# ALiBi bias carried in rows of q and k, with short matmuls for the near blocks, and an earlier third q and k

## The edit

The bias inside a tile is made of blocks of 32 tokens. The distance from a token to the edge of its block, times the slope in three bfloat16 parts, becomes 42 rows of q and k (7 block boundaries by 6, in place of 6 rows). What is left inside the 32 by 32 blocks is added by four bfloat16 matmuls per unit with 96 contraction rows and 64 columns (two heads by 32), each with its own stationary block `near_ints[:, x, a, :]`, in place of two float32r matmuls of 256 columns. The rows go into q and k with 39 transfers of SyncE's queue, spread over the blocks of the first FFN. Their integers and slopes are made on chip by GpSimd, VectorE and ScalarE during the dense stage; the 32 ScalarE and 32 VectorE instructions for `near_hi` and `near_lo` are gone, as are the distance tables read from memory.

In attention's first batch the third batch's q and k matmuls now stand before its values, VectorE rotates in slot 9 instead of 11, the copies of its parts stand in ScalarE's slots 12 and 14 instead of 13 and 15, and the fourth batch's LayerNorm stands behind them in slot 15 instead of 13.

```diff
@@ -62,6 +62,8 @@
 S1_ROWS = S2_ROWS - 2
 VW = 32
 RING = 3
+LW = 32
+LB, LQ, LP = N // LW - 1, P // LW, 3 * LW
 
 CQ, CK, CV, CP, CR, CEND = 0, 128, 256, 384, 512, 520
 
@@ -114,10 +116,10 @@
     return range(first[n], first[n + 1]) if 16 <= n < 28 else range(0)
 
 
-def near_parts(n):
-
-    per = [2, 2, 2, 2, 1, 1] + [2] * 11
-    return range(sum(per[:n]), sum(per[:n + 1])) if n < len(per) else range(0)
+def bias_rows(n):
+
+    first = [0, 2, 4, 6, 8, 9, 10, 11, 12, 13] + [13 + (26 * j + 20) // 21 for j in range(1, 22)] + [13 * RING]
+    return range(first[n], first[n + 1])
 
 
@@ -448,24 +454,11 @@
             def between_blocks(n):
 
                 if n == 0:
-                    sp.wait_ge(wu_lo_done, 1)
-                    sp.dma_start(far_v, far).then_inc(far_landed, 16)
-                if 1 <= n <= RING:
-                    i = n - 1
-                    if i == 0:
-                        sp.wait_ge(zero_done, 2 * RING)
-                    sp.dma_start(qs[i][FAR:FAR + 3, :, :], ones_rows[0:3]).then_inc(rows_landed, 16)
-                    sp.dma_start(ks[i][FAR + 3:FAR + 6, :, :], ones_rows[3:6]).then_inc(rows_landed, 16)
-                    sp.dma_start(ks[i][S1_ROWS:S2_ROWS, :, :], ones_rows[6:8]).then_inc(rows_landed, 16)
-                if n == 4:
-                    sp.wait_ge(far_step, 5)
-                    sp.dma_start(d_far.rearrange("l s h n -> h l s n"), far_l).then_inc(far_out, 16)
-                if 5 <= n < 5 + RING:
-                    i = n - 5
-                    if i == 0:
-                        sp.wait_ge(far_out, 16)
-                    sp.dma_start(ks[i][FAR:FAR + 3, :, :], d_far[:, 0]).then_inc(rows_landed, 16)
-                    sp.dma_start(qs[i][FAR + 3:FAR + 6, :, :], d_far[:, 1]).then_inc(rows_landed, 16)
+                    sp.wait_ge(zero_done, 2 * RING)
+                    sp.wait_ge(ints_done, 8)
+                    sp.wait_ge(row_slopes_done, H)
+                for j in bias_rows(n):
+                    bias_row(j // 13, j % 13)
                 if 10 <= n < 15:
                     stack_level(0, (0, 0, 0, 1, 1)[n - 10], (0, 1, 2, 0, 1)[n - 10])
                 if n == 15:
@@ -474,6 +467,24 @@
                     stack_level(1, (0, 0, 0, 1, 1)[n - 20], (0, 1, 2, 0, 1)[n - 20])
                 if n == 25:
                     stack_level(1, 2, 0)
+
+            def bias_row(i, j):
+
+                if j == 12:
+                    sp.dma_start(ks[i][S1_ROWS:S2_ROWS, :, :], ones_rows[6:8]).then_inc(rows_landed[min(i, 1)], 16)
+                    return
+                part, to = j // 2 % 3, FAR + j // 2
+                q_to, k_to = [x[i][to:to + SPREAD * (LB - 1) + 1:SPREAD, :, :] for x in (qs, ks)]
+                if j < 6:
+                    if j % 2:
+                        sp.dma_start(k_to, row_slopes[LW * part + LB + 1:LW * part + 2 * LB + 1]).then_inc(rows_landed[min(i, 1)], 16)
+                    else:
+                        sp.dma_start(q_to, row_ints[0:LB, 0, None, :].broadcast_to([LB, H, N])).then_inc(rows_landed[min(i, 1)], 16)
+                else:
+                    if j % 2:
+                        sp.dma_start(k_to, row_ints[0:LB, 1, None, :].broadcast_to([LB, H, N])).then_inc(rows_landed[min(i, 1)], 16)
+                    else:
+                        sp.dma_start(q_to, row_slopes[LW * part:LW * part + LB]).then_inc(rows_landed[min(i, 1)], 16)
 
             def pairs(r, b):
                 return yp[r][b * 2 * N:(b + 1) * 2 * N, :].rearrange("(k t p) d -> p k t d", k=2, p=P)
...
+            def slope_parts():
+
+                pool.wait_ge(slope_done, 1)
+                nc.gpsimd.tensor_copy(slope_b[:, :], slope8[0:LP, :]).then_inc(part_step, 1)
+                pool.wait_ge(part_step, 1)
+                nc.gpsimd.tensor_copy(slope_part[:, :], slope_b[:, :]).then_inc(part_step, 1)
+                for p in (1, 2):
+                    for k, at in enumerate([slice(LW * x, LW * x + LW) for x in range(p, 3)]):
+                        first = 2 + 3 * k if p == 1 else 8
+                        pool.wait_ge(part_step, first)
+                        nc.gpsimd.tensor_tensor(slope_rest[at, :], (slope8 if p == 1 else slope_rest)[at, :], slope_part[at, :],
+                                                ALU.subtract).then_inc(part_step, 1)
+                        pool.wait_ge(part_step, first + 1)
+                        nc.gpsimd.tensor_copy(slope_b[at, :], slope_rest[at, :]).then_inc(part_step, 1)
+                        pool.wait_ge(part_step, first + 2)
+                        nc.gpsimd.tensor_copy(slope_part[at, :], slope_b[at, :]).then_inc(part_step, 1)
+                pool.wait_ge(part_step, 11)
+
             for c in range(4):
                 rstd_of(0, c, 4 * c, 4)
+                if c == 2:
+                    places()
             pool.wait_ge(ids_landed, 32)
             add_ffn_bias(0, 0)
-            pool.wait_ge(const_landed, 16 * 3)
+            pool.wait_ge(const_landed, 16)
             nc.gpsimd.tensor_scalar(slope8[:, :], slope8[:, :], 8.0, None, ALU.mult).then_inc(slope_done, 1)
+            slope_parts()
             pool.wait_ge(numbered, 3)
             for c in range(1, 4):
                 scatter(0, c, lambda t, k: xn1[:, t - DT, k, :], scat1)
@@ -688,11 +736,11 @@
                     scatter2(b - 2)
                 if b == B - 1:
                     zero_scatter(1)
-                if b == 0:
-                    rstd_of(1, 3, 6, TB)
                 if b + 2 < B:
                     for step in range(3):
                         split_qk(b + 2, step)
+                if b == 0:
+                    rstd_of(1, 3, 6, TB)
                 if b >= 1:
                     number_pairs(b - 1)
                     rstd_of(2, b - 1, 2 * b - 2, TB)
@@ -832,11 +880,13 @@
                     act.wait_ge(xT_full[1], b)
                 ln_apply(1, b, 2 * b, TB, lambda t: (xnat_e if b < 2 else xnat)[:, t % TB, :])
 
-            def near_high(i, h):
-                if i == 0 and h == 0:
-                    act.wait_ge(slope_done, 1)
-                nc.scalar.activation(near_hi[i][:, h, :], dist_t_sb if i else dist_sb, ident_f, scale=slope8[:, h:h + 1]
-                                     ).then_inc(near_hi_done, 1)
+            def row_slope(h):
+
+                if h == 0:
+                    act.wait_ge(part_step, 11)
+                    act.wait_ge(ints_done, 3)
+                nc.scalar.activation(row_slopes[:, h, :], row_step[:, :], ident_f, scale=slope_part[:, h:h + 1]
+                                     ).then_inc(row_slopes_done, 1)
 
             def dense_gelu(i):
@@ -924,33 +969,31 @@
                 if i == 8:
                     xT_of(3)
                 if i >= 8:
-                    for j in (2 * (i - 8), 2 * (i - 8) + 1):
-                        near_high(j // H, j % H)
+                    row_slope(i - 8)
             blocks(0)
 
 
             act.wait_ge(split_step, 10)
-            act.wait_ge(near_done, 2 * H)
             gates(0, 4, slice(DT, NT))
             for b in range(B):
                 for s in range(16):
                     attention_exp(b, s)
                     if s == shift(b) and b + 2 < B:
                         xT_copy(1, b + 2, xT, psA[:, 0:N])
-                    if s == 1 + shift(b) and b + 2 < B:
+                    if s == (1 + shift(b) if b else 12) and b + 2 < B:
                         values(b + 2)
                     if s == 2 and b >= 1:
                         oT_copy(b - 1, 1)
                     if s == 7 and b == 0:
                         ln_at(2)
-                    if s == 13 and b == 0:
-                        ln_at(3)
-                    if s == (6 if b else 13) and b + 2 < B:
+                    if s == (6 if b else 12) and b + 2 < B:
                         part(b + 2, 0)
                     if s == 7 and b >= 1:
                         aT_copy(b - 1)
-                    if s == (8 if b else 15) and b + 2 < B:
+                    if s == (8 if b else 14) and b + 2 < B:
                         part(b + 2, 1)
+                    if s == 15 and b == 0:
+                        ln_at(3)
                     if s == 10:
                         oT_copy(b, 0)
                         if b >= 1:
 
-            def near_low(i, h):
-                dve.wait_ge(near_hi_done, i * H + h + 1)
-                nc.vector.scalar_tensor_tensor(near_lo[i][:, h, :], dist_t_sb if i else dist_sb, slope8[:, h:h + 1],
-                                               near_hi[i][:, h, :].bitcast(F32), ALU.mult, ALU.subtract).then_inc(near_done, 1)
+            def row_steps():
+
+                dve.wait_ge(at_done, 10)
+                nc.vector.tensor_scalar(side[:, :], at_row[:, 0:1], -LW * (LB + 1.5), None, ALU.is_lt).then_inc(ints_done, 1)
+                dve.wait_ge(ints_done, 1)
+                nc.vector.tensor_scalar(side_at[:, :], side[:, :], -float(N), None, ALU.mult).then_inc(ints_done, 1)
```

(138 more changed lines are left out.)

15 lines of the change are left out of this document (removed).

## What the kernel has to compute

```python
x = x + 0.5 * ffn(layernorm(x), ...)
x = x + attn(layernorm(x), qkv_w, proj_w, proj_b, slopes)   # 16 heads of 8 features
x = x + 0.5 * ffn(layernorm(x), ...)

# in attn, q and k after the rotation:
attn = jnp.einsum('bhqd,bhkd->bhqk', q, k) * SCALE
pos = jnp.arange(N, dtype=jnp.float32)
diff = pos[None, :] - pos[:, None]          # key minus query
diff = jnp.where(diff > 0, 0.0, diff)       # no bias for keys that come later
attn = attn + (diff[None] * slopes[:, None, None] * MAX_BIAS)[None]
w = jax.nn.softmax(attn, axis=-1)
```

## The kernel as it stood

| what | value |
|---|---|
| time, median of 3 (lowest to highest) | 481.32 us (480.76 to 484.81) |
| time of the profiled execution, its span | 480.61 us, 478.4 us |
| TensorE matmul busy in the span | 429.7 us (90%) |
| VectorE, ScalarE, GpSimd busy in the span | 310.5, 238.6, 237.2 us |
| 247 to 268 us, about one batch: TensorE, VectorE, ScalarE busy | 20.99, 16.37, 10.97 us |
| 163 to 184 us, attention's first batch: TensorE, VectorE, ScalarE busy | 20.27, 16.71, 11.68 us |
| 190 to 205 us: TensorE busy, mean granted clock | 10.29 of 15.00 us, 0.89 |
| chain that ended last: share of TensorE | 46% |

### One profiled run, no edit

One profiled execution on the slowest core, in us unless ns is written; L12 is line 12 of the kernel. 1 busy time (PEld: TensorE's weight loads), 2 busy tenths in 40 slices (PEclk: granted clock), 3 DMA queues, 4 the chain that ended last, 5 costly groups with the idle time before them and its releaser, 6 DMA issues.

```text
span 478.4 us, 10912 instructions
## 1 busy us (share of the span) xinstructions
PE 429.7 (90%) x3447; PEld 367.6 (77%) x3447; DVE 310.5 (65%) x935; ACT 238.6 (50%) x585; POOL 237.2 (50%) x321
## 2 busy tenths in 40 slices
PE   1999989989999898699999999999888999999990
PEld 0888878879899775476777777777668999999880
DVE  3766887868777484395958686856545575544662
ACT  3745543444443546255564747464664544444441
POOL 8267797555543414044535353514340766683441
PEclk9999999989999999899999999999998999999996
DMA  8991121214231111230111211110021222323522
GB/s 230 305 132 54 51 89 31 72 46 112 68 83 45 32 45 27 63 89 15 53 56 52 62 48 40 49 44 23 14 89 40 60 77 84 105 69 101 160 78 77
DMA packets 50633, 35.51 MB, mean 74 GB/s; under 512 B 5754, under 2 KB 47706, under 8 KB 50538
## 3 DMA queue, kind: packets, MB, share of 16 engines
q1 hardware_dynamic: 45140, 23.90, 20.7%
q0 software_dynamic: 4784, 10.54, 6.5%
q10 hardware_dynamic: 656, 0.40, 0.4%
HBM read 15.37 MB, written 13.01 MB: 59 GB/s over the span
## 4 chain that ended last, share of the span: by engine, by line
PE 46%; issue 7%; DVE 5%; ACT 5%; DMA 5%; POOL 4%; SPq 2%; ACTq 1%; POOLq 0%; DVEq 0%
PE bank L1494 6%; PE bank L1590 5%; PE bank L1629 4%; PE bank L1614 4%; PE bank L1476 3%; PE bank L1487 3%; PE bank L1478 3%; PE bank L1477 3%; POOL yp L540 3%; PE bank L1593 3%; PE bank L1594 2%; PE bank L1617 2%; PE bank L1618 2%; DMA qk_rows<-wd 1%; ACTq L874 1%
## 5 line engine op out<-in xcount | busy, mean ns | idle before, releaser
L540 POOL DMA_INDIRECT yp<-scr,dest x77 | 76.9, 999 | 88.3 <-ACT scr L774 79.0
L1267 DVE TENSOR_REDUCE nm<-bank 128x2 f32<-128x512 f32 x128 | 84.1, 686 | 42.5 <-PE bank L1594 40.3
L881 ACT ACTIVATE stage<-bank 128x512 f32<-128x512 f32 x128 | 74.2, 596 | 69.3 <-PE bank L1618 62.1
L1494 PE MATMUL bank<-wd,scr 128*128 (+1 forms) x462 | 65.2, 277 | 1.3 <-ACT scr L767 1.3
L1158 DVE TENSOR_TENSOR scr<-bank,scr 128x352 f32<-128x352 f32 x77 | 40.3, 523 | 39.7 <-ACT scr L787 39.2
L767 ACT ACTIVATE scr<-bank 96x128 f32<-96x128 f32 x77 | 21.1, 274 | 86.7 <-DVE scr L1141 84.3
L1476 PE MATMUL bank<-wu,xbT 128*128 x154 | 56.9, 370 | 6.0 <-DVE scr L1158 3.4
L1494 PEld LDWEIGHTS bank<-wd,scr 128*128 128x128 f32 (+1 forms) x462 | 58.2, 193 | 1.9 <-issue 1.7
L1590 PE MATMUL bank<-qk_rows 126*128 126x256 bf16 x256 | 50.8, 280 | 5.0 <-DMA qk_rows<-lev 4.3
L1614 PE MATMUL bank<-qk_rows 128*128 128x256 bf16 x256 | 50.1, 277 | 3.4 <-DMA qk_rows<-wd 2.7
L1478 PE MATMUL bank<-wu,xbT 128*128 x154 | 50.6, 328 | 0.0
(11 more groups left out here) (218 smaller groups left out, 943.2 us busy)
## 6 DMA issues: line engine op xcount, KB each, us to landing
qk_rows<-lev SPq DMA_DIRECT2D x96, 64.0 KB
scr<-xs SPq DMA_DIRECT2D x77, 64.5 KB, 1.9
stage<-yp SPq DMA_DIRECT2D x8, 256.0 KB, 4.7
scr<-yp SPq DMA_DIRECT2D x6, 256.0 KB, 3.1
stage<-in_w SPq DMA_DIRECT2D x8, 176.0 KB, 4.3
stage<-in_v SPq DMA_DIRECT2D x8, 176.0 KB, 4.5
xs<-qk_rows SPq DMA_DIRECT2D x3, 451.5 KB, 12.5
yp<-scr,dest POOLq DMA_INDIRECT x77
```

The source lines that it names most:

```text
L540: nc.gpsimd.indirect_dma_start(out=yp[PHASE[n]][:, :], out_offset=bass.IndirectOffsetOnAxis(ap=dest[:, n:n + 1], axis=0), in_=ysb[:, n % Y ...
L881: nc.scalar.activation(probs[:, g % RING, kt, 2 * (hp % 2):2 * (hp % 2) + 2, :], psS2[(b * 16 + j) % 3][:, :].rearrange("p (h n) -> p h n" ...
L1267: nc.vector.tensor_reduce(nm[:, qt, 2 * hp:2 * hp + 2], psS1[i % 2][:, :].rearrange("p (h n) -> p h n", h=2), AX.X, ALU.max, negate=True). ...
L1494: i = nc.tensor.matmul(ph[n % len(ph)][:, 3 * P:4 * P], hTs[0:w, n % 2, k * P:(k + 1) * P], wd[0:w, bass.ds(experts[n], 1), k, :].rearrang ...
```

## A guess before measuring

TensorE was taken to set attention's pace, with VectorE close behind. The sum was 481.3 - 10 (short matmuls) - 5 (first batch's order) - 0.5 (set-up), about 466 us, with a range of 457 to 475 us.

## On the chip

Run time went down by 0.96%.

The changed kernel took 478.67 us (median of 18 runs, 475.05 to 484.54), the kernel before 482.07 us (median of 18, 480.30 to 488.56). The ratio is 0.9904, with a 95% interval of 0.9874 to 0.9934: 3.4 us less by the medians, 4.6 us by the ratio, which compares the means of the executions in the faster of two states alone. The profiled execution took 479.91 us with a span of 478.1 us.

The account below looks back on a forecast made before the run.

Parts of the forecast that it names:

- the order of the first batch: Attention's first batch: copying the first part some 4 us earlier gains 4 us of wait and 1 us of clock.
- The row transfers: SyncE's queue: the 39 row transfers are spread and cost nothing visible.
- The size of the short matmuls: Attention scores: 0.04 to 0.045 us per short matmul, 0.066 us saved per unit, about 17 us of TensorE over 256 units.
- The share of it that shortens the kernel: Attention: 60% of the 17 us saved on TensorE counts, 10 us.
- VectorE as close behind: Attention: VectorE at 16.4 us per batch, and the row maxima that free two buffers, stand close behind TensorE.
- the 4.27 us wait: End of attention's first batch: TensorE idles 4.27 us until 12 transfers land; the new order gains 4 us of it.
- The set-up: Dense stage and routed blocks: row set-up falls into slack and 32 VectorE instructions leave, 0 to 1 us gained.
- The way to the slower side in the forecast: Attention: short matmuls stay at 0.118 us, near costs 0.47 us, about 536 us; slower by over 1% had chance 0.05.

## Review

### Why the prediction was wrong

The forecast was 466 us, a gain of 15.5 us; measured were 478.67 us against 482.07 us. **The main cause: the bias rows' transfers on SyncE's queue stood between the transfers that batch 0 of attention waits for, and that gave back 6.1 us of the gain (4.6 us by the ratios).** With nothing changed but their place, behind those transfers, the changed kernel took 472.56 us. The gain fell 12.1 us short of the forecast; these transfers are 6.1 us of that, and the order of the first batch, below, 3.4 us. The forecast had said that the 39 row transfers are spread and cost nothing visible; that is the step that failed.

- **The row transfers (forecast 0, measured 6.1 us lost).** Each holds the queue for about 0.8 us, where the old ones took 0.25 to 0.35 us. I had looked at where they stand in the program and not at who shares their queue: it also issues the 12 transfers that stack batch 0's q and k. Their last pair left at 125.64 us instead of 117.18 us, and TensorE, which runs in order, stood 5.11 us in the middle of the routed blocks and ran at half speed behind it. Put behind the stack, the last pair left at 116.69 us, the wait was gone, and attention began at 163.7 us instead of 172.0 us.
- **The size of the short matmuls (forecast 0.066 us saved per unit, 17 us in all; measured 0.13 us and 33 us).** The bound was read from three short matmuls in 0.16 us, 0.053 us each at most, which includes the switch to the next kind of matmul. In their own stream they follow each other in 0.03 us. The 0.236 us of the two matmuls that they replace was half of a unit and not a spacing: by their starts those two took 0.32 us and the two long ones 0.15 us, so what is sure is the unit's fall from 0.47 to 0.34 us.
- **The share of it that shortens the kernel (forecast 60%, measured 28%).** The short matmuls alone, in the kernel before, took it from 482.63 to 473.27 us: 9.4 of 33 us. The forecast's 10 us was right only because this step and the one before it were wrong in opposite ways. In the changed kernel 240 of the 256 units lie behind the first exponential, 31 us of saving. Attention fell by 8.0 us, from 192.5 to 184.5 us. TensorE's idle time in it grew by 13.9 us, and the granted clock fell from 0.92 to 0.84 in one stretch of 21 us and from 1.00 to 0.92 in another, together about 3.4 us of full speed. The rest, some 5 us, is idle time that the records count as busy, by this estimate: a short matmul is recorded as 0.19 us long and costs 0.03 us, so a pause behind one shows 0.16 us too short, and TensorE pauses 54 times instead of 20, which makes 34 times 0.16, 5.4 us. This sum explains where the time went in one pair of profiles; which of the waits it would take to get it back isn't shown.
- **What attention waits for instead.** I had named VectorE as close behind. Halving the keys of the row maxima took 33 us off VectorE and only 4.8 us off the changed kernel, and 31 us and 3.7 us in the kernel before. What is left are many short waits along chains over several engines: the copy of the transposed LayerNorm before the routing scores (6.1 us in all), the row maxima (5.8 us), the LayerNorms of later batches (4.3 us, 3.5 of it for the fourth), the transfer of the maxima's rows (3.0 us). That no single one of them is the limit is argued from these waits and not shown by a run that takes them away.
- **The order of the first batch (forecast 5 us, measured 1.6 us).** The mechanism came as forecast: the stacking transfers start 5 us earlier, counted from attention's first exponential. But the step that took the 4.27 us wait for gained didn't ask what would end last next. The LayerNorm of the fourth batch had been moved behind the copies on ScalarE and behind the splitting on GpSimd, and TensorE waits 3.54 us for it, with a lower clock behind that, not a higher one. With the old order the changed kernel took 480.28 us (ratio 0.9946, 0.9913 to 0.9980, against 0.9904, 0.9874 to 0.9934), so even the sign of the 1.6 us is only likely.
- **The set-up (forecast 0 to 1 us gained).** It made GpSimd's memsets end at 82.36 us instead of 78.22 us, and a copy of three numbers per partition on VectorE was held for 5.76 us by them, with TensorE idle for 3.35 us. With a maximum of two inputs in place of the copy, and the row transfers late in both, that wait was gone and no time was gained (474.07 against 472.56 us): TensorE now waited 2.04 us for a load of tokens on SyncE's queue, whose first row transfer had itself stood 3.5 us for those memsets, and the fifth block was only 0.55 us ahead. This wait was real, and another ended right behind it.
- **The range (457 to 475 us).** The measured parts, 9.4 and 1.6 us gained and 6.1 us lost, sum to 4.9 us gained; measured were 3.4 us by the medians and 4.6 us by the ratio. The way to the slower side in the forecast, that a short matmul doesn't get below 0.118 us, is ruled out by its 0.03 us. What the range lacked was a term for a shared queue.

### What to carry to other kernels

Price a transfer by what it holds up on its own queue as well as by its bytes: list what else that queue issues, and put anything that is needed late behind what an in-order engine needs next. A saving on a busy engine is worth what its neighbours can follow; that TensorE was busy 20.99 of 21 us did not mean that its time alone was the path, and sparing 31 to 33 us on either of two engines brought 4 to 9 us. When a reordering takes away a wait, look for what was moved to make room, because that ends last next.

### What the runs showed of the hardware

- A bfloat16 matmul of 64 columns and 96 rows with its own load of 128 columns costs 0.03 us in a stream. Four of them take 0.12 us, and a unit of two bfloat16 matmuls of 256 columns with these four takes 0.34 us, where with two float32r matmuls of 256 columns it took 0.47 us.
- A transfer of 7 partitions by 8 KB (56 KB) holds SyncE's queue for 0.73 to 1.26 us in the routed blocks of the changed kernel, mostly 0.8 to 0.9 us, a pair that stacks 64 KB each for 1.24 to 1.67 us in most cases of the two kernels, and a load of 64.5 KB onto 128 partitions for 0.34 us.
- A copy between SBUF tensors of three elements per partition on VectorE lasted 5.76 us beside a run of GpSimd memsets, and the same work as a maximum of two inputs 0.15 us.
- After 5.11 us without work TensorE ran with 0.29 us from matmul to matmul instead of 0.16 us; the granted clock was 0.50 from 128.90 to 133 us, the lower of its two levels (1.2 and 2.4 GHz).
